# The gate bias of the second layer's experts taken out of the matmuls

**Trace summary.** How to read it: one execution, slowest core, us unless ns; L and a number is a source line. 1 busy time by engine, 2 the same in 40 slices (tenths; PEclk the granted TensorE clock), 3 DMA queues, 4 the chain that set the end, 5 groups by cost and what they waited for, 6 DMA issues and landing times.

```text
span 1541.2 us, 25266 instructions
## 1 busy us (share of the span) xinstructions
PE 1318.2 (86%) x6313; PEld 595.6 (39%) x6313; DVE 1342.7 (87%) x3714; ACT 1176.2 (76%) x1354; POOL 416.0 (27%) x623
## 2 busy tenths in 40 slices
PE   3798687878865999989999899999999998999997
PEld 2466455555542233333333333333333333333333
DVE  4786687868868899999999999999999999999988
ACT  1566576767726988888888888888888888888860
POOL 1702100000000333333333334333333433343310
PEclk9899899989977999999999999999999999999999
DMA  5001200000000001000000000000000000000001
GB/s 176 14 1 35 13 1 0 0 0 0 0 1 18 14 18 28 18 24 17 17 17 27 24 17 17 17 27 17 24 17 17 19 25 24 17 17 17 27 25 31
DMA packets 36761, 31.59 MB, mean 20 GB/s; under 512 B 4102, under 2 KB 33593, under 8 KB 36722
## 3 DMA queue, kind: packets, MB, share of 16 engines
q1 hardware_dynamic: 35698, 29.79, 6.5%
q0 software_dynamic: 1024, 1.35, 0.9%
HBM read 29.12 MB, written 2.75 MB: 21 GB/s over the span
## 4 chain that ended last, share of the span: by engine, by line
PE 37%; DVE 19%; issue 11%; DVEq 2%; ACT 1%; POOL 0%; POOLq 0%; ACTq 0%
PE ps L1282 12%; PE ps L1295 10%; DVE arena L1021 9%; DVE arena L1007 6%; PE ps L1361 3%; PE ps L1331 3%; PE ps L1348 3%; PE ps L1339 2%; PE ps L1347 2%; DVE spread L1073 1%; DVE z L1047 1%; DVE nmax L1013 1%; PE ps L1303 1%; DVEq L1064 1%; DVEq L1020 1%
## 5 line engine op out<-in xcount | busy, mean ns | idle before, releaser
L1021 DVE SCALAR_TENSOR_TENSOR arena<-arena,ps 128x512 f32<-128x512 f32 x1024 | 674.5, 677 | 62.3 <-PE ps L1295 61.0
L1157 ACT ACTIVATE arena<-arena,eps 128x4096 f32<-128x4096 f32 x128 | 474.4, 3710 | 42.4 <-DVE arena L1007 29.8
L1295 PE MATMUL ps<-spread,sel 128*128 128x512 f16 x1024 | 356.2, 385 | 77.4 <-DVE arena L1021 68.3
L1258 POOL TENSOR_SCALAR arena<-kT,negq 128x512 f32<-128x512 f32 x240 | 171.0, 712 | 533.6 <-DVE arena L1021 530.6
L1149 ACT ACTIVATE arena<-kT,q 128x512 f32 (+1 forms) x360 | 239.2, 719 | 67.7 <-DVE arena L1021 67.7
L1282 PE MATMUL ps<-arena,phi_cols 128*32 128x512 f32 x2048 | 276.1, 613 | 7.8 <-ACT arena L1157 7.8
L1295 PEld LDWEIGHTS ps<-spread,sel 128*128 128x128 f16 x1024 | 96.7, 97 | 452.8 <-DVE arena L1021 365.8
L1007 DVE TENSOR_SCALAR arena<-kT,q 128x512 f32 (+1 forms) x424 | 219.1, 528 | 0.3 <-PEq L760 0.3
L1264 POOL TENSOR_SCALAR arena<-arena,q 128x512 f32<-128x512 f32 x240 | 176.0, 733 | 23.2
L486 ACT ACTIVATE kT<-ps,region 128x512 f32<-128x512 f32 x128 | 88.0, 688 | 105.2 <-DVE region L556 98.7
L1348 PE MATMUL ps<-z,wge 128*128 128x512 f32 x256 | 137.4, 618 | 0.0
(11 more groups left out here) (197 smaller groups left out, 1827.6 us busy)
## 6 DMA issues: line engine op xcount, KB each, us to landing
wge<-in_e_wg SPq DMA_DIRECT2D x32, 256.0 KB
w1e<-in_e_w SPq DMA_DIRECT2D x32, 128.0 KB, 2.1
w2e<-in_e_w SPq DMA_DIRECT2D x32, 128.0 KB, 2.1
w3e<-in_e_w SPq DMA_DIRECT2D x32, 128.0 KB, 2.1
region<-in_w SPq DMA_DIRECT2D x1, 2048.0 KB
out<-x SPq DMA_DIRECT2D x4, 256.0 KB, 2.7
region<-in_wqk SPq DMA_DIRECT2D x1, 512.0 KB, 4.8
region<-in_wv SPq DMA_DIRECT2D x1, 512.0 KB, 5.3
```

The costliest lines, as they stand in the source:

```text
L1021: dve.scalar_tensor_tensor(feat[:, j, k, :], feat[:, j, k, :], 1.0, psB[:, k % BANKS, :], ALU.mult, ALU.mult, accum_out=sums[:, j, gg, c:c ...
L1157: act.activation(grp, grp, ACT.Sqrt, bias=eps[:]).then_inc(e_ready, 2)
L1258: pool.tensor_scalar(feat[:, j, QUADS * gg + c, :], kT[:, b * N:(b + 1) * N], HUGE, negq[:, b % 2, at - b * N // 2:at - b * N // 2 + 1], A ...
L1295: pe.matmul(psB[:, k % BANKS, :], sel[:, gg, c, :], spread[:, j, :], start=True, stop=True).then_inc(bc_done, 1)
```

**Old kernel.**

| | before |
|---|---|
| median of 3 runs | 1538.5 us (1536.68 to 1538.64) |
| the profiled execution, its own time | 1543.14 us |
| its span in the profile | 1541.2 us |
| mean granted TensorE clock | 0.973 of full speed |
| PE busy | 1318.2 us (86%) |
| DVE busy | 1342.7 us (87%) |
| ACT busy | 1176.2 us (76%) |
| POOL busy | 416.0 us (27%) |

**Computes.**

```python
def _expert_ffn(x, w1, b1, w2, b2, wg, bg, w3, b3):
    x1 = jnp.einsum('bsh,hf->bsf', x, w1) + b1
    x2 = jnp.einsum('bsh,hf->bsf', x, w2) + b2
    z = x1 * x2
    s = jax.nn.silu(jnp.einsum('bsf,fg->bsg', z, wg) + bg)
    return jnp.einsum('bsg,gh->bsh', s, w3) + b3
```

```python
e = jax.nn.relu(_rho_signed_sqrt(q[:, :, None, :] + k[:, None, :, :]))
scores = jnp.einsum('bija,a->bij', e, Wphi)
ex = jnp.exp(scores - m)
Ew = jnp.einsum('bij,bija->bia', ex, e)
```

**Patch.** The row of ones times the bias leaves the gate's accumulation. All biases are loaded once as columns, and half of each is made once. Tanh adds the half bias as a column; GpSimd adds one to its result in place (`lift`); VectorE's silu adds the bias to the product and multiplies. The slots of the silus, of the gate's four pieces and of the next block's first right product are other ones.

```diff
--- before.py
+++ after.py
@@ -127,7 +127,7 @@
         g.exT = sb("exT", [P, 2, TB, P])
         g.sumsT = sb("sumsT", [P, 2, P])
         g.b1e, g.b2e, g.b3 = sb("b1e", [P, GT, E]), sb("b2e", [P, GT, E]), sb("b3", [E, D])
-        g.bge, g.ones = sb("bge", [1, DFF]), sb("ones_row", [1, 1])
+        g.bge, g.bgh = sb("bge", [P, GT, E]), sb("bgh", [P, GT, E])
 
         g.w1e, g.w2e = sb("w1e", [P, DFF]), sb("w2e", [P, DFF])
         g.wge, g.w3e = sb("wge", [P, GT * DFF]), sb("w3e", [P, GT * D])
@@ -432,7 +432,10 @@
                      (g.b1e[:], g.e_b1), (g.b2e[:], g.e_b2), (g.b3[:], g.e_b3))
             for v, src in small:
                 sp.dma_start(v, src).then_inc(small_in, 16)
-            sp.wait_ge(small_in, 16 * len(small))
+            for f in range(GT):
+                sp.dma_start(g.bge[:, f, :], g.e_bg[:, f * P:(f + 1) * P].rearrange("e p -> p e"),
+                             allow_slow_non_contiguous=True).then_inc(small_in, 16)
+            sp.wait_ge(small_in, 16 * (len(small) + GT))
             sp.wait_ge(eo_out, 16)
 
         @block.gpsimd
@@ -734,7 +737,6 @@
     pool.memset(g.sumsT[:], 0.0)
     pool.memset(g.exT[:], 0.0)
     pool.memset(g.eps[:], EPS_RHO)
-    pool.memset(g.ones[:], 1.0)
     pool.memset(g.rho, -math.sqrt(EPS_RHO))
     pool.wait_ge(made, 2)
     v = g.sel[:].rearrange("p g c (h a) -> p g c h a", h=2)
@@ -923,7 +925,7 @@
         feat = g.arena[:].rearrange("p (s k n) -> p s k n", s=2, k=PAIRS)
         kT, q2, V, exT, sumsT, sel, weT = g.kT2, g.q2, g.V2, g.exT, g.sumsT, g.sel, g.weT
         phi_cols, eps = g.phi_cols, g.eps
-        b1, b2, bg, ones = g.b1e, g.b2e, g.bge, g.ones
+        b1, b2, bg, bgh = g.b1e, g.b2e, g.bge, g.bgh
         ex = sb("ex2", [P, 2, N])
         exh = sb("exh", [P, N], F16)
         spread = sb("spread", [P, 2, N], F16)
@@ -957,6 +959,7 @@
         shareT_done, shareT_kept, halved = sem("shareT_done"), sem("shareT_kept"), sem("halved")
         b3_done, b3_added = sem("b3_done"), sem("b3_added")
         act_passed = sem("act_passed")
+        lifted, bg_halved = sem("lifted"), sem("bg_halved")
         negq_ready, pool_cut, pool_feat = sem("negq_ready"), sem("pool_cut"), sem("pool_feat")
 
 
@@ -990,7 +993,7 @@
             return not last or (late[1] == 1 and late[3] == 1)
 
 
-        SPLIT_AT, SILU_AT = (7, 1), ((6, 2), (6, 3))
+        SPLIT_AT, SILU_AT, LIFT_AT = (7, 1), ((7, 0), (7, 2)), 6
         AHEAD_EXP = (1, 0)
 
         def slot_parts(m):
@@ -1049,9 +1052,9 @@
 
                 def silu(m, f):
 
-                    dve.wait_ge(tanh_ready, m * GT + f + 1)
-                    dve.scalar_tensor_tensor(s[:, f, :], s[:, f, :], 1.0, (psZ, psX)[f], ALU.add,
-                                             ALU.mult).then_inc(s_ready, 1)
+                    dve.wait_ge(lifted, m * GT + f + 1)
+                    dve.scalar_tensor_tensor(s[:, f, :], (psZ, psX)[f], bg[:, f, bass.ds(m % E, 1)], s[:, f, :],
+                                             ALU.add, ALU.mult).then_inc(s_ready, 1)
 
                 def add_experts(m, i, first=False):
 
@@ -1113,6 +1116,7 @@
                             dve.tensor_copy(shareT[c], b3_banks[c][0:E, :]).then_inc(shareT_kept, 1)
 
                         dve.tensor_scalar(share, share, 0.5, None, ALU.mult).then_inc(halved, 1)
+                        dve.tensor_scalar(bgh[:], bg[:], 0.5, None, ALU.mult).then_inc(bg_halved, 1)
                     if n == GROUPS + AHEAD_EXP[0]:
                         largest(0, 0)
                     if n == GROUPS + AHEAD_EXP[0] + 1:
@@ -1190,7 +1194,9 @@
                         act.wait_ge(y_done, m)
                     for f in range(GT):
                         act.wait_ge(gate_done, m * GT + f + 1)
-                        act.activation(s[:, f, :], (psZ, psX)[f], ACT.Tanh, scale=0.5).then_inc(tanh_ready, 1)
+                        act.sem_inc(act_passed, 1)
+                        act.activation(s[:, f, :], (psZ, psX)[f], ACT.Tanh, bias=bgh[:, f, bass.ds(m % E, 1)],
+                                       scale=0.5).then_inc(tanh_ready, 1)
 
                 def tile(t, first=False, last=False):
                     for j in range(2):
@@ -1211,6 +1217,7 @@
                             if makes(late, first, last):
                                 roots(*late[0:3])
 
+                act.wait_ge(bg_halved, 1)
                 for n in range(2 * GROUPS):
                     roots(n // GROUPS, n // GROUPS, n % GROUPS, ahead=True)
                     if n == GROUPS + AHEAD_EXP[1]:
@@ -1235,9 +1242,18 @@
                     for h in range(2):
                         if m or h:
                             pool.wait_ge(placed, 2 * m + h)
+                        pool.wait_ge(lifted, (m + 1) * GT)
                         made = min(m * sum(ON_POOL) + sum(ON_POOL[:-1]), (MB - 2) * sum(ON_POOL))
                         pool.wait_ge(pool_feat, made)
                         pool.tensor_copy(v[h * A:(h + 1) * A, :, :, h], sums[h * A:(h + 1) * A, j]).then_inc(placed, 1)
+
+                def lift(m):
+
+                    if m:
+                        pool.wait_ge(placed, 2 * m)
+                    for f in range(GT):
+                        pool.wait_ge(tanh_ready, m * GT + f + 1)
+                        pool.tensor_scalar(s[:, f, :], s[:, f, :], 1.0, 1.0, ALU.mult, ALU.add).then_inc(lifted, 1)
 
                 def features(m, gg):
 
@@ -1265,9 +1281,11 @@
 
                 for m in range(MB):
                     for gg in range(GROUPS):
+                        if gg == LIFT_AT:
+                            lift(m)
+                        if gg == GROUPS - 1 and m + 2 < MB:
+                            place(m)
                         if m + 2 < MB:
-                            if gg == GROUPS - 1:
-                                place(m)
                             features(m + 2, gg)
                     if m + 2 >= MB:
                         place(m)
@@ -1342,11 +1360,9 @@
                 def gate(m, f, half):
                     if half == 0 and f == 0:
                         pe.wait_ge(z_ready, (m + 1) * GT)
-                        pe.wait_ge(wg_in, (m + 1) * 32)
-                    if half == 0:
-                        pe.matmul((psZ, psX)[f], bg[0:1, f * P:(f + 1) * P], ones[0:1, 0:1].to_broadcast([1, N]), start=True, stop=False)
+                        pe.wait_ge(wg_in, (m + 1) * 16)
                     ins = pe.matmul((psZ, psX)[f], wg[:, half * DFF + f * P:half * DFF + (f + 1) * P], z[:, half, :],
-                                    start=False, stop=(half == 1))
+                                    start=(half == 0), stop=(half == 1))
                     if half:
                         ins.then_inc(gate_done, 1)
 
@@ -1374,13 +1390,13 @@
                             (2, 1): lambda: right_product(m, 1),
                             (2, 3): lambda: none or down(m - 1, 0),
                             (3, 1): lambda: none or down(m - 1, 1),
-                            (3, 3): lambda: gate(m, 0, 0),
-                            (4, 1): lambda: gate(m, 0, 1),
-                            (4, 3): lambda: gate(m, 1, 0),
-                            (5, 1): lambda: gate(m, 1, 1),
+                            (3, 2): lambda: gate(m, 0, 0),
+                            (4, 0): lambda: gate(m, 0, 1),
+                            (4, 2): lambda: gate(m, 1, 0),
+                            (4, 3): lambda: gate(m, 1, 1),
                             (6, 1): lambda: transpose_ex(m, j, none),
                             (6, 3): lambda: final or left_product(m + 1, 0, first=1 if none else 0),
-                            (7, 1): lambda: final or right_product(m + 1, 0),
+                            (7, 3): lambda: final or right_product(m + 1, 0),
                         }
                         pe.wait_ge(spread_ready, m + 1)
                         for gg in range(GROUPS):
@@ -1433,7 +1449,6 @@
                 def load_gate(e):
                     sp.dma_start(wg[:].rearrange("p (t n) -> p t n", t=GT),
                                  g.e_wg[bass.ds(e, 1), :, :].rearrange("e (t p) n -> p (e t) n", p=P)).then_inc(wg_in, 16)
-                    sp.dma_start(bg[:], g.e_bg[bass.ds(e, 1), :]).then_inc(wg_in, 16)
 
                 def load_down(e):
                     sp.dma_start(w3[:].rearrange("p (t n) -> p t n", t=GT),
```

**Predicted.** VectorE was taken to set the second layer's pace, TensorE just behind. Terms of -0.5, +1.05 and +0.13 gave +0.7 us a block, +21 us over 31 blocks, shaded to +15: 1553 us, range 1536 to 1572.

**Effect.** Change in run time: +7.1%.

With the change the kernel took 1647.6 us (median of 10 runs, 1641.3 to 1657.2), beside 1537.9 us before (median of 10): the ratio is 1.0715, 95% interval 1.069 to 1.0739, 110 us slower. The forecast was 1553 us, with a range up to 1572.

The account below looks back on a forecast made before the run.

Parts of the forecast that it names:

- VectorE sets the pace and waits only for TensorE's broadcasts: Second layer, 700 to 1300 us: a block takes 32.5 us, VectorE waiting only for TensorE's broadcasts, 1.7 us a block.
- The silu and the right product at the end of the block: Block end: the next block's first broadcast must wait for silu and product, about 1.05 us a block new VectorE idle time.
- The gate's pieces closer together: Groups 3 and 4: 0.3 to 0.6 us of a reduce's 0.94 us wait stays; some 0.5 us a block comes back.
- The silu with the bias column: VectorE's silu: 744 instead of 679 ns, costing 0.13 us a block for two.
- GpSimd's plus-one passes: On GpSimd: the passes fit into its idle time and were given no cost.
- The sum at full clock: Per block: -0.5 + 1.05 + 0.13 = +0.7 us, over 31 blocks +21 us.
- what else may even out: Whole kernel: allowance that shaded the summed +21 us to +15 us.

**Why the prediction had the direction right and the size wrong.**

The prediction said 1553 us, with a range of 1536 to 1572; measured were 1647.6 us, against 1537.9 before.

**The main cause.** The change made the kernel 110 us slower chiefly because TensorE's clock fell to half twice in nearly every block (31 times in the 16.8 blocks from 700 to 1300 us), behind idle stretches that the change opened or lengthened. With matmuls of no use (fillers) put into both stretches, all else as in the changed kernel, the granted clock of the second layer was 1.00 instead of 0.91 and the loss was 32 us instead of 110: 77 us are the clock. 52 of them come with the stretch ahead of the right product (fillers there alone: +57 us), 25 with the one in group 5.

**VectorE sets the pace and waits only for TensorE's broadcasts: right.** A block grew from 32.5 to 35.8 us, and that wait from 1.7 to 4.8 us.

**The silu and the right product at the end of the block: right as a mechanism.** The prediction said that the right product, now straight behind the last silu and straight ahead of the next block's first broadcast, would leave VectorE without work for 1.05 us more a block. With only these slots moved in the kernel before, it took 54 us more, TensorE waited 2.2 us a block for the silu, and VectorE's wait grew by 1.5 us; 7 of 17.6 blocks had a fall of the clock in them. With the clock held up by fillers the changed kernel shows the term as it was meant. Timeline of that kernel, the reduces behind the last silu of a block:

```profile
1009.87 0.69 DVE L1025 SCALAR_TENSOR_TENSOR arena<-arena,ps 128x512 f32<-128x512 f32 x1 [0.83 <-PE ps L1314]
...
1011.18 0.69 DVE L1025 SCALAR_TENSOR_TENSOR arena<-arena,ps 128x512 f32<-128x512 f32 x1 [0.22 <-PE ps L1314]
...
1012.72 0.69 DVE L1025 SCALAR_TENSOR_TENSOR arena<-arena,ps 128x512 f32<-128x512 f32 x1 [0.23 <-PE ps L1314]
...
1013.79 0.69 DVE L1025 SCALAR_TENSOR_TENSOR arena<-arena,ps 128x512 f32<-128x512 f32 x1 [0.38 <-PE ps L1314]
```

They wait 1.66 us in all. In the kernel before the last three stood there in nearly the same sizes, 0.18, 0.23 and 0.38 us, and the first was not there:

```profile
1024.89 0.69 DVE L1021 SCALAR_TENSOR_TENSOR arena<-arena,ps 128x512 f32<-128x512 f32 x1 [0.18 <-PE ps L1295]
...
1026.42 0.69 DVE L1021 SCALAR_TENSOR_TENSOR arena<-arena,ps 128x512 f32<-128x512 f32 x1 [0.23 <-PE ps L1295]
```

That is +0.87 us, where 1.05 was said. Two times bear it out: the changed kernel with both fillers took 1571.2 us, and with the silus and the right product put back and fillers in group 5 alone it took 1543.5 us; the difference of 28 us is 0.9 us for each of 31 blocks.

**The gate's pieces closer together: right.** The prediction said that of the 0.94 us for which a reduce waits in group 4, 0.3 to 0.6 us would stay; 0.54 stayed. With the gate's pieces at their old slots and only the bias gone nothing of it stayed in the blocks read, so this rest is the price of the new slots. **The silu with the bias column: right**, 746 ns against 744 said. **GpSimd's plus-one passes, priced at nothing: right**, as VectorE had 0.0 us of idle time ahead of its silus from 700 to 1300 us.

**The sum at full clock: right, 0.7 us a block.** With both fillers a block takes 33.2 us against 32.5, +0.7 us. The prediction took 6 of its 21 us off for what else may even out; nothing did.

**The step that failed: every term was priced at full clock.** The kernel before had a granted clock of 1.00 from 520 to 1480 us, and the prediction put the cost of the clock at nothing without giving a reason; it cost 77 us. It worked out that the broadcast would have to wait for silu and product and what VectorE would lose by it, but not what TensorE would do meanwhile: nothing stands between its last broadcast of the block and the silu, and it was idle for 1.93 us. Nor was it asked what the 2.2 us of bias matmuls did besides costing time: they kept TensorE busy. With only these matmuls gone and every slot as before, the clock fell behind group 5 in 11 of 18.9 blocks, where before it never fell. The kernel before, too, has short waits of TensorE in group 5 (0.6 us each), at a clock of 1.00. With the gate's work thinner and earlier the waits there are 1.04, 0.87 and 0.46 us in the changed kernel, and the clock falls behind them. The moved slots and the thinner work add up to more than their sum: moving the silus and the right product costs 54 us while the bias matmuls and the old gate slots stand, and 98 us once they are gone (110 us above the kernel before with them moved, 11 with them put back). The Trainium skill, "TensorE: Matmul & The Clock Gate", section "A second HAM failure mode: psum-queue depth-cycling", tells of a kernel in which small idle times between groups of matmuls made the clock go back and forth between its two levels; this case's windows agree, with 1.00, 0.50 and 1.00 inside one block.

**A term that was missed: ScalarE's late start.** The halved bias is needed by the first tanh, far into the first block, but ScalarE waits for it ahead of its very first root. VectorE makes it behind 32 features. From the first feature to the first maximum it took 26.1 us before and 36.7 after: +10.7 us, once. With only the slots moved in the kernel before it was 26.0 us, and in all six kernels with the halved bias 36 to 39 us. Putting the wait later was not tried.

**The account of the 110 us.** 77 us are the clock and 10.7 us the late start. The remaining 22 us are what is left; they agree with the 0.7 us that each of 31 blocks is longer at full clock, whatever the fillers themselves delay included. That the bias's removal is worth something was right as well: with only the bias moved and all slots as they were, the kernel took 1526.4 us, 15.5 less than before. The gate's new slots then cost 27 us of that again, of which only 7 came back with fillers in group 5; most of the rest is a wait of 0.55 us a block behind the first gate piece, which now shares slot (3,2) with a scores group. The same fillers brought 25 us where the silus and the right product were moved; why the falls behind group 5 cost more there is not shown. So the change as a whole lost by its slots, and not by moving the bias, though without the bias matmuls the same slots cost more.

**What to carry to other kernels.**

Where TensorE is the second-busiest engine by a small margin, price a change twice: once for what it makes the others wait, and once for the idle stretch that it opens in TensorE, since the work behind that stretch can take nearly double its time (the right product 2.08 us instead of 1.13 here). A work item that waits for another engine should not be the last thing ahead of the work that feeds that engine; keep a slot or two of other work between. And a new wait at the head of an engine's program is better put where its operand is first used; here it cost 10.7 us at the head, and the other place was not tried.

**What the runs showed of the hardware that was not expected.**

A granted clock of 0.50 followed idle times of under 2 us each. The longest single one of TensorE in the changed kernel's blocks from 520 to 1480 us was 1.93 us, with busy time of 1.07 of 3 us around it, and in group 5 there were three shorter ones with busy time of 1.47 of 4 us. But the length of one idle time does not tell: with only the silus and the right product moved, TensorE was idle for 2.2 us at the same place of each block, and the clock fell in 7 of 17.6 blocks. The same matmuls at either level: a scores group 1.06 and 1.93 us, the right product 1.13 and 2.08 us. Fillers of 0.2 us each, up to 19 a block, paid for themselves: 1647.6 us without, 1571.2 us with them. Taking matmuls out lowered the clock: without the bias matmuls and with all slots as before it was 0.97 from 700 to 1300 us instead of 1.00, though the kernel was 15.5 us faster.

ScalarE's tanh from PSUM took 604 ns without and 694 ns with a bias column, VectorE's silu 679 and 746 ns.
